# Moving the delta-times-u product of a Mamba scan from GpSimd to VectorE

**Profiler page.** One profiled execution on the slowest core, in us unless ns is written; L12 is line 12 of the kernel. 1 busy time (PEld: TensorE's weight loads), 2 busy tenths in 40 slices (PEclk: granted clock), 3 DMA queues, 4 the chain that ended last, 5 costly groups with the idle time before them and its releaser, 6 DMA issues.

```text
span 952.2 us, 12409 instructions
## 1 busy us (share of the span) xinstructions
PE 854.5 (90%) x5109; PEld 523.2 (55%) x5114; DVE 568.9 (60%) x700; ACT 436.5 (46%) x646; POOL 283.9 (30%) x131
## 2 busy tenths in 40 slices
PE   6787898887988899999999999999899799989977
PEld 3233333333454466666666666665788466656755
DVE  3799999899981333233435444545892543474686
ACT  3774664745526645555543211224545222332475
POOL 0189999899840000000000000001007990000000
PEclk9799999998999999999999999999779899999999
DMA  9566766568944000000000160012000000000001
GB/s 308 157 175 176 199 178 176 155 177 227 251 118 177 1 1 2 1 1 1 1 1 2 55 249 1 1 46 88 3 3 1 1 1 1 1 1 1 2 0 45
DMA packets 20120, 70.91 MB, mean 74 GB/s; under 512 B 3072, under 2 KB 4736, under 8 KB 18816
## 3 DMA queue, kind: packets, MB, share of 16 engines
q1 hardware_dynamic: 20064, 70.12, 25.1%
HBM read 66.31 MB, written 3.41 MB: 73 GB/s over the span
## 4 chain that ended last, share of the span: by engine, by line
PE 58%; DVE 12%; DMA 9%; ACT 9%; POOL 7%; issue 4%; SPq 0%; POOLq 0%; DVEq 0%; ACTq 0%
PE ps L1168 10%; PE ps L1084 9%; PE ps L1248 6%; PE ps L1232 6%; DMA region_b<-m_rows 5%; PE ps L1131 4%; PE ps L1156 3%; POOL region_c L420 3%; DMA region_c<-m_rows 3%; PE ps L973 3%; POOL region_b L420 2%; PE ps L1089 2%; PE ps L925 2%; DVE region_c L1654 2%; PE ps L1058 2%
## 5 line engine op out<-in xcount | busy, mean ns | idle before, releaser
L437 POOL TENSOR_TENSOR x<-x,region_a 128x2048 f32<-128x2048 f32 x1 | 4.5, 4524 | 384.1 <-DVE xn L1565 384.1
L420 POOL TENSOR_TENSOR region_c<-region_c,region_b 128x1024 f32<-128x1024 f32 x42 | 100.8, 2407 | 49.1 <-DMA region_b<-m_rows 44.4
L973 PE MATMUL ps<-region_c,ident 128*128 128x512 f32 x168 | 87.2, 646 | 18.2 <-POOL region_c L420 12.8
L1654 DVE TENSOR_TENSOR_SCAN region_c<-region_c,ps 128x1024 f32<-128x1024 f32 x43 | 97.8, 2283 | 2.0 <-ACT ps L569 0.8
L1168 PE MATMUL ps<-region_c 128*128 128x256 f32 x384 | 90.1, 381 | 0.0
L1168 PEld LDWEIGHTS ps<-region_c 128*128 128x128 f32 x384 | 72.4, 190 | 25.0 <-issue 16.8
L1731 DVE COPY region_b<-ps 128x512 f32<-128x512 f32 x32 | 21.5, 689 | 86.9 <-PE ps L1142 86.8
L1649 DVE TENSOR_TENSOR ps<-ps,region_c 128x1024 f32<-128x1024 f32 x52 | 63.2, 1215 | 7.1 <-PE ps L961 7.0
L973 PEld LDWEIGHTS ps<-region_c,ident 128*128 128x128 f32 x168 | 32.6, 202 | 56.6 <-issue 31.6
L1084 PE MATMUL ps<-xnT,region_a 128*128 128x512 f32 x128 | 61.5, 603 | 0.8 <-ACT region_c L637 0.8
L1248 PE MATMUL ps<-region_b,region_c 128*128 128x256 f32 x256 | 60.6, 379 | 0.0
(11 more groups left out here) (223 smaller groups left out, 1614.0 us busy)
## 6 DMA issues: line engine op xcount, KB each, us to landing
region_b<-m_rows SPq DMA_DIRECT2D x43, 512.0 KB, 4.9
region_c<-m_rows SPq DMA_DIRECT2D x21, 512.0 KB, 4.7
xn<-m_brows SPq DMA_DIRECT2D x12, 512.0 KB, 4.6
region_a<-in_x_wo SPq DMA_DIRECT2D x2, 2048.0 KB, 12.4
m_rows<-region_b SPq DMA_DIRECT2D x4, 512.0 KB, 6.3
region_a<-in_x_wq SPq DMA_DIRECT2D x8, 256.0 KB, 8.0
region_b<-in_f_fc SPq DMA_DIRECT2D x1, 2048.0 KB, 8.1
region_b<-in_f_proj SPq DMA_DIRECT2D x1, 2048.0 KB, 13.0
```

What stands on the lines that cost most here:

```text
L420: pool.tensor_tensor(m_hc[u % 3], m_h[u % 3], m_cb[u % 3], ALU.mult).then_inc(sem("m_hc"), 1)
L973: last = pe.matmul(ps[:, 4 + c, :], ident[:, :], m_hc[u % 3][:, c * HALF:c * HALF + HALF], start=(n == 0), stop=(n == DST - 1))
L1654: dve.tensor_tensor_scan(m_h[u % 3], m_da[u % 3].rearrange("p b t -> p (b t)"), inputs(u), 0.0, ALU.mult, ALU.add).then_inc(sem("m_scan"), 1)
```

**Timings so far.**

| | before |
|---|---|
| median of 3 runs | 954.01 us (949.23 to 956.31) |
| the profiled execution | 954.01 us, span 952.2 us |
| mean granted TensorE clock | 0.957 |
| PE busy | 854.5 us (90%) |
| VectorE (DVE) busy | 568.9 us (60%) |
| ScalarE (ACT) busy | 436.5 us (46%) |
| GpSimd (POOL) busy | 283.9 us (30%) |

**Computes.**

```python
def step(state, inp):
    u, dlt, Bs, Cs = inp
    dA = jnp.exp(dlt.reshape(b, NC, DPG)[..., None] * A_g)
    du = (dlt * u).reshape(b, NC, DPG)
    state = dA * state + du[..., None] * Bs[:, :, None, :]
    y = jnp.einsum('bgdn,bgn->bgd', state, Cs).reshape(b, D_INNER)
    return (state, y)
```

**Modification.** The product du = delta·u of blocks 1 to 3 is taken from GpSimd's stream, where it stood ahead of the C product of step 14, and put into VectorE's stream behind the scan of step 15, where the product of block 0 already stood. Its waits are now VectorE's own last scan and GpSimd's last shared product.

```diff
-            def step_inputs(k):
-                pool.wait_ge(sem("m_u"), k + 1)
-                pool.wait_ge(sem("m_delta"), k + 1)
-                pool.wait_ge(sem("m_pd"), len(SHARED) * k)
-                pool.wait_ge(sem("m_dbu"), own_products(DST * k - 1))
-                pool.tensor_tensor(m_du, m_delta[k % 2].rearrange("p b t -> p (b t)"), m_u[:, k, :], ALU.mult)\
-                    .then_inc(sem("m_du"), 1)
...
             for u in range(NK * DST - 1):
                 k, n = u // DST, u % DST
-                if n == DST - 2 and k < NK - 1:
-                    step_inputs(k + 1)
...
                 if n == 0:
                     dve.wait_ge(sem("m_u"), k + 1)
                     dve.wait_ge(sem("m_delta"), k + 1)
-                    if k == 0:
-                        dve.tensor_tensor(m_du, m_delta[0].rearrange("p b t -> p (b t)"), m_u[:, 0, :],
-                                          ALU.mult).then_inc(sem("m_du"), 1)
+                    if k >= 1:
+                        dve.wait_ge(sem("m_scan"), u)
+                        dve.wait_ge(sem("m_pd"), len(SHARED) * k)
+                    dve.tensor_tensor(m_du, m_delta[k % 2].rearrange("p b t -> p (b t)"), m_u[:, k, :],
+                                      ALU.mult).then_inc(sem("m_du"), 1)
                     dve.wait_ge(sem("m_du"), k + 1)
```

**Outcome.** Run time went up by 0.53%.

| | before | after |
|---|---|---|
| median of 20 runs each, same chips | 952.07 us (947.67 to 958.78) | 957.99 us (950.94 to 963.97) |
| ratio after / before | | 1.0053, 95% interval 1.003 to 1.0076 |
| the profiled execution | 954.01 us, span 952.2 us | 952.36 us, span 950.6 us |
| first scan start to last scan start | 229.17 us | 234.06 us |

The kernel is slower by about 5.0 us (952.07 x 0.0053; 2.9 to 7.2 by the interval); the two medians differ by 5.9. The changed kernel's profiled execution is one of its fastest, and the stages behind the scans, which the change leaves alone, took 675.3 us in it from the last scan's start to the end, against 682.4 before. So the spans don't show the loss; the stage of the scans does: 4.9 us longer. A seam is from here on the passage from scan 15 of one block to scan 0 of the next; there are three.

A forecast was written before the change was run, and what follows sets the result against it. The prediction took GpSimd to set the pace between seams and VectorE's scan chain to decide across them. Three seams at 0.17 us gave about 0.5 us gained, so 953.4 us, range 948.5 to 957.5.

The forecast's parts named there:

- What ends last: Between seams GpSimd sets the pace, busy 57.66 us of a 60 us block; at the seam VectorE's chain decides.
- From step 17 GpSimd runs closed up to the next seam, as before: After waiting before steps 16 and 17 of a block, GpSimd was to run without gaps until the next seam.
- GpSimd's freed 2.34 us a seam turns into waiting: GpSimd loses 2.34 us of work per seam, but waits for VectorE's scans before steps 16 and 17 instead.
- 96.05 plus 1.23 and a short handover: First seam: scan 15's end plus VectorE's own product puts its next product at about 97.3 us, against 97.47.
- the gain of 0.17 us: What VectorE's scan chain was to gain at each of three seams, about 0.5 us in all.
- The way to the other side: VectorE's product beside busy GpSimd takes 2.34 us, not 1.23; some 3 us lost, 957 us; slower by over 1%: 0.04.
- TensorE's state sum of step 14 comes 2.3 us earlier, which removes a VectorE wait of about 0.2 us: Behind step 17 after a seam; counted as no gain, because VectorE has slack there anyway.
- the 7.0 us of removed GpSimd work: Upper limit of the gain: all of GpSimd's removed work, 2.34 us at each of three seams, giving 947 us.

**Why the prediction was wrong.**

It forecast 953.4 us, 0.5 us less than before, in a range up to 957.5. Measured were 957.99 us against 952.07 beside it: 5.9 us more by the medians, 5.0 by the ratio over all runs (1.0053, 95% interval 1.003 to 1.0076).

The main cause is a sum of two. First, VectorE's product of delta and u, with both operands in SBUF, and GpSimd's C products block each other: it took 2.1 us where 1.23 was counted, and each seam (the passage from scan 15 of one block to scan 0 of the next, three in all) became 0.92 us longer than before, 2.8 us in all. Second, TensorE's state sums no longer wait for GpSimd at the seam; TensorE then idles 4.1 us until VectorE's skip product has read the finished block's sums out of PSUM, runs at 1.2 GHz behind it, and is late with the B of step 5. The stretches from scan 0 to scan 5 cost 1.4 us more than before in one trace of the changed kernel and 2.9 in another.

- What ends last: said was that GpSimd sets the pace between the seams, but that VectorE's chain of products and scans ends last across them. Across the seam that held: with the product left out altogether, on either engine, the kernel took 950.91 us against 950.33 of before (ratio 1.0008, 0.9977 to 1.0039), so GpSimd's removed work was worth nothing that the runs can tell. Between the seams it didn't hold. "From step 17 GpSimd runs closed up to the next seam, as before" misreads the trace of before, where GpSimd waits 1.39 us for a scan of VectorE at 112.93 us and 0.36 us at 115.66. After the change VectorE in turn waits 2.06 us for TensorE ahead of step 5 of blocks 1 and 2.
- GpSimd's freed 2.34 us a seam turns into waiting: right. At the first seam it waited 1.44 and 1.09 us for VectorE's scans where it had waited 0 and 0.36.
- "96.05 plus 1.23 and a short handover": this is the step that failed. The 1.23 us came from the same product in the first block, at 38.12 us, before GpSimd's first C product. With GpSimd silent at the seam it does take 1.23 us, and with one operand read from PSUM (B in place of delta) 1.22 us; beside a GpSimd product it waits for that to end and takes 2.1. From scan 15's end to the next product it is then 2.35 us, not 1.25. Even the gain of 0.17 us wasn't there: the handover behind the scan, counted as next to nothing, was 0.20 us, and with the product unblocked the distance is 1.44 us, against 1.42 before.
- The way to the other side that it named was this one, a slow product beside a busy GpSimd, priced at three times 0.93 us and 957 us. The cause was right and the chance was set too low. That the price agrees with the 0.92 us measured is in part luck: the product was taken to last GpSimd's 2.34 us with no handover, and was 2.12 us with a handover of 0.20. That GpSimd's own next product would be held up too, 3.34 us for 2.35, wasn't foreseen, but GpSimd had slack there.
- "TensorE's state sum of step 14 comes 2.3 us earlier, which removes a VectorE wait of about 0.2 us": it does, and the sentence stops there. This is the second step that failed, a term put at nothing. Earlier sums meant more idle time ahead of the skip product, 4.10 us for 1.90 in the first block behind a seam, and the stretch at 1.2 GHz moved from the seam, where it cost 0.18 us, to where VectorE waits 2.06 us for it. TensorE resumed no later than before, 10.5 us after scan 0 against 10.8, but its two sums took 5.4 us instead of 3.7. With useless matmuls put into that idle time the changed kernel took 950.61 us, and without them 957.37 us on the same chip.
- The range: the 7.0 us of removed GpSimd work bounded the gain; the loss was bounded by the blocking alone, about 3 us, and a second loss beside it took the time out by 0.5 us.

What stays open: the shares. Either cure alone brings the time back to that of before within about 0.3%: without the blocking 0.9991 (0.9954 to 1.0027), with TensorE's wait filled 1.0004 (0.9974 to 1.0034). If the two losses simply added up, either cure should leave 1.4 to 2.9 us, a ratio of about 1.0015 to 1.003: the intervals allow nearly all of that, but their middles don't show it. The split of the loss comes from the traces, one or two per kernel and a single one of the kernel before, and the two of the changed kernel differ by 1.5 us. Both cures together weren't tried, nor the earlier skip product in the kernel before.

**What to carry to other kernels.**

Take an instruction's duration from a row with the same neighbours: here VectorE's product with two SBUF operands was dearer beside a busy GpSimd by 0.9 us, about what was left of GpSimd's product (1.0 us), and one operand in PSUM avoided it. When a change lets TensorE finish early, look for its next wait and for the work behind it, since the idle time can cost more clock than the earlier finish gains. Before work is moved off a busy engine, follow the engine's next two handovers: where it would only wait longer for another engine, as GpSimd did here for 1.44 and 1.09 us, the removed work brings nothing there.

**What the runs showed of the hardware.**

The instruction that waits isn't always the next to go. A predicated copy of the softplus on VectorE, two SBUF operands, takes 1.34 us at 34.33 us of the kernel before, ahead of GpSimd's first product. Beside GpSimd's products a copy of the same size took 3.3 to 3.4 us in all but two of 24 executions in the eight traces: it ran when the GpSimd product under way had ended. In block 0 of two traces (the changed kernel with GpSimd's C product of step 14 held back, and the one with the product of delta and u left out), code that neither edit touches, it took 8.0 us. VectorE's timeline of the first of them:

```profile
80.83 8.03 DVE L1618 COPY_PREDICATED region_a<-region_a,region_b 128x1024 f32<-128x1024 uint32 x1 [1.41 <-POOL region_b L390]
```

and GpSimd's:

```profile
80.64 2.37 POOL L412 TENSOR_TENSOR region_c<-region_c,region_b 128x1024 f32<-128x1024 f32 x1
82.94 2.38 POOL L412 TENSOR_TENSOR region_b<-region_c 128x1024 f32<-128x1024 f32 x1
85.26 2.37 POOL L417 TENSOR_TENSOR xn<-xn,region_c 128x1024 f32<-128x1024 f32 x1
```

The GpSimd product under way and two more behind it went ahead of the waiting copy, which ended 1.23 us after GpSimd ran dry at 87.63. It cost 4.6 us. Here the measurement goes against the rule of the Trainium skill's page "SBUF — State Buffer", section "Who interferes with whom", that the order of issue decides who blocks: the copy stands at 80.83 us, the two products that passed it at 82.94 and 85.26. The runs of each kernel spread over 8 to 13 us; this may be one reason, but only the two traces show it. Had it struck at a seam, the new product would by estimate have cost another 2.3 us, the length of one more GpSimd product, or more; in the four traces of kernels that have it beside a busy GpSimd, twelve seams, it never did.

TensorE's clock fell to 1.2 GHz for a few microseconds behind waits of 1.9 us in some blocks and not in others (the kernel before, behind waits of 1.90 us each: in block 1 clock 1.00 from 112 to 116 us, in block 2 clock 0.57 from 169 to 173 us). Behind waits of 4.10 us the sums were slow each time, thirteen times in five traces, at a granted clock of 0.50 to 0.60 over the 4 us that followed. The Trainium skill, page "TensorE: Matmul & The Clock Gate", Part 1, section "What's actually happening", says that "the default state is throttled, and activity releases the throttle". The run with matmuls added in that idle time agrees: in block 1 they drew the slow stretch onto themselves, and in block 2 the clock was 1.00 from 160 to 185 us.
